# The inverse-count product one group ahead, and the dense work of node tile 0 at two places of a tile

## What was changed

The inverse product of a group is issued inside the group ahead of it, after that group's fourth chunk, and the transpose of the next group's relations after the second chunk (before: after the fourth). The product of the very first group stands ahead of the pass; a tile's last group takes the next tile's inverse counts, for which it waits on `s_inv_in`. The 20 products for tile 0 (`heavy_sums0`) move from behind the tile's first group to the place before its last group; the next layer's table (`table2`) stays behind the first. One semaphore increment on the sync engine and one on VectorE close the counts at the end.

```diff
@@ sync engine, after the loop over tiles
                 load_inv(D + 2, D + 1)
                 store_messages(0, y2_tab, D, D - 1)
+            sp.sem_inc(s_inv_in, 1)
...
@@ VectorE, end of the first pass
             dve.sem_inc(s_cols[0], 1)
+            dve.wait_ge(s_rel_ps, p_end)
+            dve.sem_inc(s_rel_t, 1)
...
@@ TensorE
-            def group_sums(k, p, slot, chunk_sums, first=False, last=False):
+            def group_sums(k, p, slot, chunk_sums, first=False, last=False, following=None):
                 after, landed = pe.snap(p + 1), pe.snap(p * 16)
-                if k == 0:
-                    inverse_counts(p, slot)
                 for q in range(U):
...
                     chunk_sums(q, slot, first and q == 0, last and q == U - 1).then_inc(s_free[k], 1)
+                    if k == 0 and q == 1:
+                        transpose_relations(after)
                     if k == 0 and q == UH:
-                        transpose_relations(after)
+                        if following is not None:
+                            pe.wait_ge(s_inv_in, following)
+                        inverse_counts(after, slot if following is None else pe.snap(following % 2))
...
-                    group_sums(k, last, slot, chunk_sums, last=True)
+                    if middle is not None:
+                        middle(D)
+                    group_sums(k, last, slot, chunk_sums, last=True, following=pe.snap(D + 1))
...
             def between0(D):
                 if type(D) is not int:
                     table2(D - 2)
+
+            def middle0(D):
                 heavy_sums0(D - 1, pe.snap((D - 1) % 2) if type(D) is not int else 0)
...
             clear(heavy_acc(0, 3))
-            gathering(0, start0, chunk0, stop0, between0, after0)
+            pe.wait_ge(s_inv_in, 1)
+            inverse_counts(1, 1)
+            gathering(0, start0, chunk0, stop0, between0, after0, middle0)
```

More of the change, by code:

```diff
@@ L1340, in group_sums, with gathering @@
                     chunk_sums(q, slot, first and q == 0, last and q == U - 1).then_inc(s_free[k], 1)
+                    if k == 0 and q == 1:
+                        transpose_relations(after)
                     if k == 0 and q == UH:
-                        transpose_relations(after)
+                        if following is not None:
+                            pe.wait_ge(s_inv_in, following)
+                        inverse_counts(after, slot if following is None else pe.snap(following % 2))
             def acc(bank, n=1):
                 return psum[:, bass.ds(bank, n), 0:P].rearrange("p o f -> p (o f)")
-            def gathering(k, start, chunk_sums, stop, between=None, after=None, begin=1, tab=rest):
+            def gathering(k, start, chunk_sums, stop, between=None, after=None, middle=None, begin=1, tab=rest):
                 def tile(D, slot):
```

## What the kernel has to compute

```python
def rgcn_conv(x, src, dst, etype, W, root, bias):
    n = x.shape[0]
    seg = dst * R + etype                      # R = 5 relations
    x_src = x[src]
    agg = jax.ops.segment_sum(x_src, seg, num_segments=n * R)
    cnt = jax.ops.segment_sum(jnp.ones((src.shape[0],), x.dtype), seg, num_segments=n * R)
    agg = jnp.where(cnt[:, None] > 0, agg / jnp.maximum(cnt, 1.0)[:, None], 0.0)
    agg = agg.reshape(n, R, -1)
    return jnp.einsum('nrd,rdk->nk', agg, W) + x @ root + bias
...
h = jnp.concatenate([x, node_emb[node_type]], axis=-1)            # 256 wide
h = jax.nn.relu(rgcn_conv(h, src, dst, edge_type, W1, root1, b1)) # the first pass
h = jax.nn.relu(rgcn_conv(h, src, dst, edge_type, W2, root2, b2))
h = rgcn_conv(h, src, dst, edge_type, W3, root3, b3)
```

## The kernel as it stood

| | |
|---|---|
| time, median of 3 runs | 5536.09 us (5535.55 to 5539.26) |
| the profiled execution's own time | 5532.0 us |
| its span | 5530.2 us |
| TensorE busy | 4219.1 us (76%) |
| VectorE busy | 2956.3 us (53%) |
| GpSimd busy | 3193.4 us (58%) |
| ScalarE busy | 964.8 us (17%) |
| mean granted TensorE clock | 0.801 of full speed |

### Its profile

How to read it: one execution, slowest core, us unless ns; L and a number is a source line. 1 busy time by engine, 2 the same in 40 slices (tenths; PEclk the granted TensorE clock), 3 DMA queues, 4 the chain that set the end, 5 groups by cost and what they waited for, 6 DMA issues and landing times.

```text
span 5530.2 us, 98229 instructions
## 1 busy us (share of the span) xinstructions
PE 4219.1 (76%) x20761; PEld 2975.1 (54%) x20764; DVE 2956.3 (53%) x6694; ACT 964.8 (17%) x3611; POOL 3193.4 (58%) x3064
## 2 busy tenths in 40 slices
PE   4777678778787878888877777775848888888873
PEld 1223366666666555555545555554746666666652
DVE  5444332322222777788867777776973333333335
ACT  0111111111111111111211111111531111111112
POOL 0000176666664777777767777773007777777750
PEclk7688777777877999999999999998975555555556
DMA  2011233333333122222322222332523333333320
GB/s 71 26 48 60 74 96 110 113 115 112 122 121 121 58 70 81 81 92 92 106 80 69 73 79 87 92 92 75 189 104 95 96 96 96 95 96 97 95 71 12
DMA packets 318265, 492.02 MB, mean 89 GB/s; under 512 B 98090, under 2 KB 221228, under 8 KB 314556
## 3 DMA queue, kind: packets, MB, share of 16 engines
q0 software_dynamic: 108864, 246.74, 16.1%
q1 hardware_dynamic: 209372, 244.94, 13.2%
HBM read 406.11 MB, written 85.29 MB: 89 GB/s over the span
## 4 chain that ended last, share of the span: by engine, by line
DMA 31%; PE 31%; issue 16%; POOL 11%; DVE 7%; DVEq 2%; ACT 2%; POOLq 1%; ACTq 0%; SPq 0%
DMA msg_r<-y_tab,idx_r 20%; POOL msg_r L495 11%; DMA msg_r<-z_tab,idx_r 10%; PE psum L1453 6%; PE psum L1598 4%; PE psum L1388 3%; PE psum L1599 2%; PE psum L1268 1%; PE psum L1280 1%; DVE h_t L1143 1%; PE psum L1550 1%; PE psum L1300 1%; DVE hot_r L984 1%; PE psum L1400 1%; PE psum L1415 1%
## 5 line engine op out<-in xcount | busy, mean ns | idle before, releaser
L495 POOL DMA_INDIRECT msg_r<-y_tab,idx_r x2160 | 2252.8, 1043 | 1539.2 <-issue 1177.8
L1453 PE MATMUL psum<-shot_r,hotb_r 128*128 128x400 bf16 x5760 | 1222.4, 335 | 397.8 <-DMA msg_r<-y_tab,idx_r 365.2
L495 POOL DMA_INDIRECT msg_r<-z_tab,idx_r x882 | 934.0, 1059 | 619.5 <-issue 541.6
L1453 PEld LDWEIGHTS psum<-shot_r,hotb_r 128*128 128x128 bf16 x5760 | 478.1, 98 | 804.2 <-DMA msg_r<-y_tab,idx_r 441.4
L1008 DVE TENSOR_SCALAR shot_r<-iota_h,edge_g 128x1600 bf16<-128x1600 f16 x1440 | 907.0, 685 | 0.0
L571 ACT COPY idx_r<-row_i 128x1 int32 x2142 | 409.8, 191 | 2530.1 <-DMA msg_r<-y_tab,idx_r 2411.2
L1598 PE MATMUL psum<-msg_r,shot_r 128*128 128x128 f32 x1764 | 659.8, 476 | 176.1 <-DMA msg_r<-z_tab,idx_r 131.2
L1388 PE MATMUL psum<-hot_r,msg_r 128*128 128x128 f32 x2880 | 587.5, 361 | 200.0 <-DMA msg_r<-y_tab,idx_r 106.9
L1388 PEld LDWEIGHTS psum<-hot_r,msg_r 128*128 128x128 f32 x2880 | 491.9, 253 | 314.9 <-DMA msg_r<-y_tab,idx_r 171.3
L1598 PEld LDWEIGHTS psum<-msg_r,shot_r 128*128 128x128 f32 x1764 | 428.6, 301 | 388.8 <-DMA msg_r<-z_tab,idx_r 331.7
L887 DVE TENSOR_TENSOR shot_r<-iota_h,dst_g 128x384 f32<-128x384 f16 x294 | 167.4, 569 | 700.3 <-PE psum L1599 700.0
(11 more groups left out here) (276 smaller groups left out, 3783.5 us busy)
## 6 DMA issues: line engine op xcount, KB each, us to landing
msg_r<-in_attr SPq DMA_DIRECT2D x882, 64.0 KB
h_t<-count_tab SPq DMA_DIRECT2D x25, 1600.0 KB, 6.7
count_tab<-w_s SPq DMA_DIRECT2D x48, 800.0 KB, 3.8
msg_r<-y_tab,idx_r POOLq DMA_INDIRECT x2160, 2.6
xn<-heavy_tab SPq DMA_DIRECT2D x76, 320.0 KB
y_tab<-y_s SPq DMA_DIRECT2D x25, 640.0 KB, 2.9
xn<-y_tab SPq DMA_DIRECT2D x25, 640.0 KB, 4.1
y_tab<-y_s SPq DMA_DIRECT2D x50, 320.0 KB, 2.2
```

The lines of the kernel that those rows point to most:

```text
L495: pool.indirect_dma_start(out=msg_r[:, q, 0:width], out_offset=None, in_=table, in_offset=bass.IndirectOffsetOnAxis(ap=idx_r[:, q:q + 1], ...
L1453: ins = T.matmul(psum[:, 4 + b, 0:CB], hotb_r[:, q, :], shot_r[:, q, b * CB:(b + 1) * CB], start=first, stop=last)
```

## Measured

Change in run time: -1.6%.

The changed kernel took 5442.99 us (median of 4 runs, 5435.24 to 5459.60), the kernel before 5535.82 us; the ratio is 0.9843, with a 95% interval of 0.9819 to 0.9866. The profiled execution took 5440.45 us with a span of 5438.6 us, 91.6 us less than the span of before. Counted from the trace: the first gather of the first pass starts 6.7 us earlier (636.63 against 643.38 us), the stretch from the first to the last gather of that pass is 86.2 us shorter (1034.7 against 1120.9 us), and what follows is 1.4 us longer.

The account below looks back on a forecast made before the run. The first pass was taken as paced by GpSimd's gathers waiting on TensorE's chunk sums. Gains of 0.8 and 2.3 us made 3.1 us at 24 tiles, 75 us: 5536 - 75 = 5461 us, range 5420 to 5508 us.

Parts of the forecast that it names:

- its two terms: Gains at each tile's start: 0.8 us net before the first group's sums, 2.3 us before the second's.
- the pass is paced by GpSimd's waits on the chunk sums: First pass: GpSimd refills half a message buffer only after TensorE sums its three chunks; waits of 211.6 us.
- nothing is gained away from a tile's start: Elsewhere gathers run at their own pace, so hiding the inverse product in the middle of a group is worth nothing.
- the later passes are untouched: Passes after the first: the change was claimed to leave them as they were.
- the wait on the second group: Tile's start, before the second group's sums: 3.9 us of work leaves, wait of 2.69 us; 2.3 us counted.
- the first place: Before a new tile's first group: 1.66 us taken out, partly offset by products delaying the last group; 0.8 us net.
- the moved products would fill idle time: Before a tile's last group: part of 2.40 us fills waits for indicators, rel_g and y_s; the rest delays it.
- The way to the other side: Denser TensorE at half clock, products over 4 us, first wait lengthened; near 5550 us; chance of slower 0.04.

## Afterwards

### Why the prediction was right

The main cause: in the first pass GpSimd's gathers waited, at every tile's start, for sums that TensorE made late, and the change took about half of those waits away. Summed over the starts of 23 tiles, the waits on the sums of a tile's last, first and second group were 157.5 us before and 73.4 us after, and the pass from its first to its last gather became 86.2 us shorter, of 91.6 us in the whole span. The two parts of the change are worth more together than apart. With the inverse product ahead alone the kernel took 5477.9 us and the pass, from its first gather to its last, was 38.5 us shorter than in the kernel before. (The runs compared here, both ends included, carry a lower bound on the group numbers loaded from memory; with it the kernel before took 5519.6 us and the changed one 5444.8 us.) Moving the products of tile 0 as well took another 37.1 us off, at 5444.8 us. The move without the inverse product ahead was worth only 15.6 us, at 5499.6 us: TensorE's program order then puts the 20 matmuls (2.49 us) ahead of the inverse product, so that VectorE's turn follows them instead of lying under them.

Part of the waits went by TensorE's clock. In the kernel before with the bound, the last four matmuls that TensorE does to start a tile took 1.22 instead of 0.71 us at 9 of the 23 tile starts, and there the three waits were 8.3 us a tile, against 5.3 us at the others. (At one start with 1.22 us the granted clock was 0.50 of full speed, at one with 0.71 us it was 1.00.) With the inverse product ahead alone no start was at the slower rate, with both parts 2 were. By this about 27 of the 71.9 us that the three waits lost between the two kernels with the bound go with those starts (an estimate: nine times 3.0 us). What raised the clock there no run isolates.

- The forecast was 5461 us, 75 us off, from 3.1 us at each of 24 tile starts; measured were 5443.0 us, 92.8 us off. Between the two kernels with the bound it was 74.8 us, and the three waits lost 71.9 us, or 3.13 us at each of 23 starts. That the sum came out so near is in part luck, because its two terms were off in opposite directions (third point) and the clock was left out.
- That the pass is paced by GpSimd's waits on the chunk sums held: the pass lost 86.2 us, its three waits 84.1 us. That nothing is gained away from a tile's start held too: all other excess went from 4.7 to 3.3 us, leaving out the one wait at the pass's begin, 21.8 and 21.2 us. That the later passes are untouched held: from the last gather of the pass to the end it took 3765.9 us before and 3767.3 us after.
- The terms by place were mis-sized. For the wait on the second group 2.3 us a tile was counted, from a tile that showed 2.69 us, 0.30 us of which every gather has ahead of it; over all tiles it was 38.2 us, 1.7 a tile, so 2.3 could not be had. It lost 28.8 us, 1.25 a tile (with the bound 23.7 us, 1.03). For the first place 0.8 us net was counted; the wait on the first group lost 75.2 us and one on the last group came up with 19.9 us, together 55.3 us, 2.4 a tile (with the bound 70.9 and 22.7 us, together 48.2 us, 2.1).
- The step that failed was to price each place by itself, from one tile. The gathers pass a delay on: one that is late at the last group finds the first group's sums less late. With the inverse product ahead alone the wait on first groups lost 79.6 us, those on last and second groups gained 43.7 us, and 35.9 us were left, 1.56 a tile. That is near one round trip of TensorE and VectorE (1.46 to 1.66 us in the timeline), but it is not that for every tile: 35.0 us of it fell on the nine tiles that had started at the slower rate and no longer did, and next to nothing on the other 14 (74.2 us before, 73.4 us after).
- The sum had no term for the clock at the first place. The tile that it was read from started at the lower level: its start products took 3.61 us (1612.24 to 1615.85), those of the same tile in the changed kernel, at the higher level, 2.02 us (1541.90 to 1543.92). These 1.59 us are about as much as the 1.66 us that the sum took out there.
- It was said that the moved products would fill idle time, among it TensorE's wait for the relations ahead of the transpose. They do fill it, but it is a wait that the change made larger, 18.0 before and 36.7 us after: the transpose now comes two chunks earlier and waits in the last group for VectorE, which scales tile 0's counts first. With four fifths of the moved products left out that wait was 62.3 us and the time the same, 5446.2 us.
- The way to the other side, more half clock through denser packing and over 4 us for the moved products, did not come about: the granted clock of the pass rose from 0.77 to 0.84, and one of the moved products took a median of 275 ns, as before. The mean clock went with the gain but did not order the runs: the move alone had 0.83 at 5499.6 us, the inverse product ahead alone 0.80 at 5477.9 us, and idle matmuls before each last group left the clock at 0.80 and cost 16 us.

### What to carry to other kernels

Where one engine paces a loop, add up its waits over a whole period before pricing a change: a wait that shrinks at one place often comes back at the next, and only the sum over the tile (3.13 us here) is time. An in-order engine hides work under another engine's turn only if what starts that turn stands ahead of the work in its program: the same 20 matmuls at the same place were worth 15.6 us while the round trip still followed them, and 37.1 us once it had been started a group earlier. Read an engine's clock where the wait arises and not as a mean: 0.80 against 0.77 over the pass hid that nine of 23 tile starts had run at the slower rate and none did any more. Work issued earlier asks its producer earlier, so look at what the producer does first; here the scaling of tile 0's counts now stands before the copy that the transpose waits for.

### What the runs showed of the hardware

TensorE's granted clock went down and up within a single tile. The changed kernel, 1484 to 1504 us (columns as in the windows above):

```profile
1484.00:1488.00 4.00, 3.63 (x26) 2.84 (x25) 1.29 (x7) 0.41 (x3) 3.08 (x4) 1.00 0.28 73
1488.00:1492.00 4.00, 2.34 (x13) 1.66 (x13) 1.54 (x12) 0.64 (x4) 3.09 (x4) 0.86 0.35 101
1492.00:1496.00 4.00, 3.87 (x15) 3.05 (x16) 0.74 (x3) 0.67 (x4) 3.08 (x4) 0.50 0.35 102
1496.00:1500.00 4.00, 4.00 (x29) 3.82 (x29) 1.99 (x14) 0.57 (x3) 3.09 (x4) 0.79 0.36 102
1500.00:1504.00 4.00, 2.42 (x22) 2.17 (x21) 1.44 (x4) 0.57 (x3) 2.35 (x3) 1.00 0.33 98
```

It fell to the lower level (0.50, 1.2 GHz) in a stretch in which TensorE was busy for 2.34 of 4 us, with waits of about 0.6 us for gathered chunks, and came back to 2.4 GHz (1.00 from 1500 us on) in the second of two in which it was busy nearly throughout. The Trainium skill, in "TensorE: Matmul & The Clock Gate", section "HAM oscillation — how this bites in real kernels", describes a clock that falls anew in every tile across the waits for transfers; the tile shown here agrees, with 1.00, 0.50 and 1.00 again within 20 us. It matters for single waits: in the kernel before, the last four matmuls that start a tile took 1.22 us at 11 tile starts and 0.71 us at 12, and the wait on the first group was 6.5 us on average at the 11 and 3.8 us at the 12.

The time of one kernel spread: the 34 runs of the kernel before lay between 5494 and 5539 us, the 4 of the changed kernel between 5435 and 5460 us. What makes the difference from run to run stays open.
